# A graph layer with residual and normalizing: root, reciprocal and shift taken for two groups of nodes at once

## The chip, the cores and the metric

The kernel runs on one core of a Trainium2 chip. The metric is the device time of one execution in microseconds (us). A core has a matrix engine (PE; PEld is its loading of weights), a vector engine (DVE), a scalar engine (ACT), a general engine (POOL) and one that issues transfers (SP). Each runs its own list of instructions in order, and they wait for each other through semaphores: counters that one instruction raises and another waits for.

## The reference

There are 50,000 nodes with 96 features, and 50,000 edges sorted by destination. Two graph convolutions follow each other. Each takes, for every node, the maximum over its incoming edges of a message, adds the node's own row times a matrix and a bias, and applies a leaky ReLU. Then comes the part that the change touches: the second layer's output is added to the input and each row is normalized.

```python
def _egnn_conv(x, src, dst, edge_attr, W_msg, W_edge, W_root, b):
    msg = x[src] @ W_msg + edge_attr @ W_edge
    agg = jax.ops.segment_max(msg, dst, num_segments=x.shape[0])
    agg = jnp.where(jnp.isneginf(agg), 0.0, agg)
    return agg + x @ W_root + b
...
c1 = leaky_relu(_egnn_conv(X, ..., W1_msg, W1_edge, W1_root, b1))
c2 = leaky_relu(_egnn_conv(c1, ..., W2_msg, W2_edge, W2_root, b2))
...
y = x + c2
out = (y - mean(y)) / sqrt(var(y) + 1e-5)     # over the 96 features
```

## The kernel before

The work is cut into 98 groups of 512 nodes or edges: 128 partitions with 4 rows (`u`, of U = 4) each; the last group has 84 partitions. Two stages work on edges (up to about 1047 us of the trace); they find the messages' maxima. The third, the node stage, does both layers' node part and the normalizing, from about 1047 us to the end. The change lies in the node stage alone.

The order of the node stage is written out by hand. Each engine runs a loop over the groups, and in pass j it works at several groups at different points of a pipeline. I call DVE's pass j a step and ACT's pass j a body. "Even" and "odd" are the parity of j.

DVE's step j (function `step`, called by `body`) does, in this order:

- `lower` for group j-2 (L1112, tile c): the leaky ReLU of layer 2, the maximum of PE's result and ACT's scaled copy of it. It waits for ACT's `scale`.
- `add_x` for the same group (L982, tile y), in even steps only. The odd groups are added by POOL, which starts once `lower` is done.
- `invert` for group j-4 (L1133, tile rstd): the reciprocal of the standard deviation, 4 numbers in each partition. It waits for ACT's `root`.
- `take_stats` for group j-3 (L1119, tile stats), four instructions.
- `shift_means` for group j-4 (L1138, tile shift): one number in each partition, minus the mean of row 3 times its rstd.
- `normalize_left` for group j-4 (L1149, tile result): rows 0 to 2, three instructions.
- `leak1` for group j (L1105, tile c): the leaky ReLU of layer 1. It waits for ACT's `bias`.
- `moments` for group j-3 (L1127, tile mean_var): mean and variance from the stats, four instructions.

ACT's body j does `scale` for group j-2 (L1213, tile c), `root` for group j-4 (L1220, tile std), `clear_empty` for group j+2 (L1190, tile item_n, four instructions), `bias` for group j (L1206, tile biased), `normalize_right` for group j-5 (L1230, tile result, row 3) and `x_copy` for group j+18 (L1199, tile x_cols), as long as there is such a group. `root(j-4)` waits for `moments(j-4)`, which DVE does at the end of its step j-1.

PE runs a body ahead: in its own pass j it computes layer 1 of group j (L1062, L1066), transposes x for group j+18 (L1052) and computes layer 2 of group j-1 (L1076, L1080), whose last part waits for `leak1(j-1)`. POOL issues two gathers for each group (L1021), and adds x for odd groups (L982). SP loads x and stores the results (L1003).

Rings of buffers hold the tiles between engines: 6 for y, result, mean_var, shift and rstd, 2 for std and stats, 4 for c of layer 2.

## Time and profile before

| | |
|---|---|
| time, median of 3 runs | 1413.28 us (1411.29 to 1415.25) |
| profiled execution: its own time | 1410.87 us |
| profiled execution: its span | 1409.1 us |
| PE busy | 1114.8 us (79%) |
| DVE busy | 1149.0 us (82%) |
| ACT busy | 740.2 us (53%) |
| POOL busy | 1011.0 us (72%) |

The shares are means over three stages with different limits: ACT is at 53% over the whole and close to always busy in the node stage. The span lies within the execution's own time; 1.8 us lie around it. All times in the rows below are microseconds from the span's start, unless marked ns.

A row of the timeline names a start, a length, the engine, the line, the operation and its tiles. The length includes the time until the last element is written, so the next instruction of the same engine often starts before it is over. What one instruction takes from its engine is the distance between its start and the next one's.

### The profile page before, as it was taken

How to read it: one execution, taken by the hardware profiler on the slowest of the kernel's cores; microseconds unless marked ns; L12 is line 12 of the kernel's file. 1: busy time of each engine (PE TensorE's matmuls, PEld its weight loads, DVE VectorE, ACT ScalarE, POOL GpSimd, SP SyncE). 2: the span in 40 equal slices, each digit the busy share in tenths (PEclk: the TensorE clock that was granted, in tenths of full speed). 3: DMA queues.
4: the chain of work that ended last, by engine and by line, in shares of the span. 5: the costliest groups of instructions: out<-in, count | busy, mean ns of one | idle time of the engine just before them, and what ended most of it. 6: DMA issues, size and time to landing. Idle time of an engine off the chain costs nothing.

```text
span 1409.1 us, 22536 instructions
## 1 busy us (share of the span) xinstructions
PE 1114.8 (79%) x6096; PEld 718.7 (51%) x6096; DVE 1149.0 (82%) x3320; ACT 740.2 (53%) x1669; POOL 1011.0 (72%) x1048
## 2 busy tenths in 40 slices
PE   3777777775887848878877869888669999999995
PEld 1444444443665635555545445555246666666653
DVE  4799899997887757777778878877608999999998
ACT  1222222222655534444444435444259999999985
POOL 7777777777777757777777777777447777777762
PEclk9999899997999888999999989999879999999998
DMA  7556556554777656878787777777577777777662
GB/s 154 169 156 168 146 156 166 157 169 115 220 212 201 178 151 192 241 225 241 222 246 215 226 218 235 229 229 218 169 213 207 224 222 223 222 220 221 175 176 91
DMA packets 228097, 275.50 MB, mean 196 GB/s; under 512 B 95551, under 2 KB 168519, under 8 KB 227972
## 3 DMA queue, kind: packets, MB, share of 16 engines
q1 hardware_dynamic: 146602, 113.44, 27.6%
q0 software_dynamic: 38176, 77.02, 24.3%
q10 hardware_dynamic: 43194, 83.59, 15.8%
q8 instruction: 51, 0.84, 0.2%
q14 instruction: 74, 0.61, 0.2%
HBM read 171.09 MB, written 102.82 MB: 194 GB/s over the span
## 4 chain that ended last, share of the span: by engine, by line
DVE 14%; PE 10%; ACT 10%; DMA 10%; POOL 9%; issue 9%; ACTq 1%; SPq 0%; POOLq 0%; DVEq 0%
POOL item_b L766 9%; DMA item_b<-near,index_b 7%; ACT item_n L1190 3%; PE messages_b L793 3%; PE picked L208 3%; DVE c L1105 2%; DVE result L1149 2%; ACT biased L1206 2%; DVE stats L1119 2%; PE pre_b L783 2%; DVE y L982 2%; DVE c L1112 2%; PE pre_b L779 1%; ACT x_cols L1199 1%; PE rows_tb L801 1%
## 5 line engine op out<-in xcount | busy, mean ns | idle before, releaser
L399 POOL DMA_INDIRECT item<-in_x,src_all x392 | 383.8, 979 | 121.9 <-issue 118.4
L766 POOL DMA_INDIRECT item_b<-near,index_b x392 | 370.4, 945 | 129.0 <-issue 106.4
L1021 POOL DMA_INDIRECT item_n<-both,pair_first x196 | 200.5, 1023 | 61.0 <-issue 35.5
L227 DVE TENSOR_TENSOR_SCAN messages_b<-bars,messages_b 96x512 f32<-96x512 bf16 x98 | 125.8, 1284 | 95.7 <-PE messages_b L793 94.4
L227 DVE TENSOR_TENSOR_SCAN messages<-bars,messages 96x512 f32<-96x512 bf16 x98 | 125.9, 1285 | 72.1 <-issue 47.9
L208 PE MATMUL picked<-high,src_hot 128*128 128x196 bf16 x784 | 166.6, 263 | 10.6 <-DVE unused L216 10.6
L208 PE MATMUL picked<-low,src_hot 128*128 128x196 bf16 x784 | 164.8, 262 | 0.0
L914 ACT ACTIVATE lower_b<-pre_b,bias_low 96x512 f32<-96x512 f32 x98 | 66.9, 682 | 179.0 <-PE pre_b L783 178.3
L456 PE MATMUL hist<-cols_hot,rows_hot 125*128 125x392 bf16 x400 | 107.1, 397 | 55.5 <-DVE cols_hot L546 55.4
L1190 ACT ACTIVATE item_n<-item_n,filled 128x192 f32<-128x192 f32 x392 | 144.8, 441 | 10.3 <-DMA item_n<-both,pair_first 10.3
L216 DVE SCALAR_TENSOR_TENSOR unused<-iota,src_col,picked 128x196 bf16<-128x196 int16 x392 | 143.7, 402 | 0.5 <-PE picked L208 0.5
L196 ACT ACTIVATE src_hot<-src_row,row_of 128x512 bf16<-128x512 bf16 x196 | 130.1, 712 | 16.9 <-ACT feat L644 11.0
L651 ACT ACTIVATE rows_both<-rows_t 128x384 f32<-128x384 f32 x98 | 47.9, 489 | 169.9 <-PE rows_t L448 169.2
L783 PE MATMUL pre_b<-ident,item_b 128*96 128x128 f32 x392 | 66.5, 296 | 83.9 <-DMA item_b<-near,index_b 83.7
L1080 PEld LDWEIGHTS pre<-root,c 97*128 97x128 f32 (+1 forms) x784 | 94.8, 191 | 70.7 <-DVE c L1105 70.2
L783 PEld LDWEIGHTS pre_b<-ident,item_b 128*96 128x96 f32 x392 | 44.2, 133 | 158.3 <-DMA item_b<-near,index_b 136.2
L1080 PE MATMUL pre<-root,c 97*128 97x96 f32 (+1 forms) x784 | 110.4, 284 | 17.4 <-DVE c L1105 17.4
L439 PE MATMUL messages<-feat,w 128*96 128x512 f32 x196 | 114.3, 667 | 10.9 <-ACT feat L644 10.9
L232 DVE TENSOR_TENSOR_SCAN back<-bars,messages 96x512 f32<-96x512 bf16 x98 | 118.1, 1205 | 1.9 <-DVE messages L227 0.5
L232 DVE TENSOR_TENSOR_SCAN back_b<-bars,messages_b 96x512 f32<-96x512 bf16 x98 | 118.1, 1206 | 0.1
L779 PE MATMUL pre_b<-feat_b,root 96*96 96x512 f32 x196 | 102.9, 607 | 17.8 <-DMA feat_b<-src_side 17.8
L793 PE MATMUL messages_b<-feat_b,w 128*96 128x512 f32 x196 | 111.7, 654 | 4.1 <-DVE feat_b L834 4.0
(142 smaller groups left out, 2266.3 us busy)
## 6 DMA issues: line engine op xcount, KB each, us to landing
both<-rows_both ACTq DMA_DIRECT2D x97, 384.0 KB, 3.9
src_side<-feat ACTq DMA_DIRECT2D x97, 256.0 KB, 2.6
feat_b<-src_side SPq DMA_DIRECT2D x97, 256.0 KB, 4.4
near<-rows_both ACTq DMA_DIRECT2D x97, 192.0 KB
rows_both<-near SPq DMA_DIRECT2D x97, 192.0 KB
xs<-in_x SPq DMA_DIRECT2D x97, 192.0 KB, 3.1
out<-result SPq DMA_DIRECT2D x97, 192.0 KB, 3.1
src_row<-src_rows SPq DMA_DIRECT2D x98, 128.0 KB, 4.1
```

The source lines that it names most:

```text
L196: last = nc.scalar.activation(src_hot[m.pair][:, k, :], src_row[m.quad][:, :], ACT.Sign, bias=row_of[:, k:k + 1])
L208: last = nc.tensor.matmul(picked[:, u, 0:COLS2], src_hot[m.pair][:, k, u:GROUP:U], part[:, k:GROUPS:ROWS2, :], start=(k == 0 and part is h ...
L216: last = nc.vector.scalar_tensor_tensor(out=unused[:, u, :], in0=iota[:, 0:COLS2], scalar=src_col[:, bass.ds(m.index * U + u, 1)], in1=pic ...
L227: return nc.vector.tensor_tensor_scan(found, bars[:, bass.ds(g.start, g.width)], found, first, ALU.add, ALU.max)
L232: return nc.vector.tensor_tensor_scan(back[g.pair][:, 0:g.width][:, ::-1], bars[:, bass.ds(g.start + 1, g.width)][:, ::-1], messages[g.pai ...
L399: p.indirect_dma_start(item[g.slot][0:g.parts, u, 0:D], None, x[:, :], bass.IndirectOffsetOnAxis(ap=src_all[0:g.parts, g.index * U + u:g.i ...
L766: nc.gpsimd.indirect_dma_start(item[g.slot][0:g.parts, u, :], None, near[:, :], bass.IndirectOffsetOnAxis(ap=index[g.slot][0:g.parts, u:u ...
L783: last = nc.tensor.matmul(pre[g.pair][:, u:g.width:U], item[g.slot][0:g.parts, u, :], ident[0:g.parts, 0:g.parts], start=False, stop=(u == ...
L793: nc.tensor.matmul(messages[g.pair][:, 0:g.width], w2[:, :], feat[g.slot][:, 0:g.width], start=True, stop=True).then_inc(messages_ready, 1)
L1021: nc.gpsimd.indirect_dma_start(item[g.index % ITEMS][0:g.parts, 2 * h:2 * h + 2, :].rearrange("p u d -> p (u d)"), None, both[:, :], bass. ...
L1080: last = nc.tensor.matmul(to[0:g.parts, u, :], c1[g.pair][:, u, 0:g.parts], root2[:, :], start=False, stop=(u == U - 1))
L1190: last = s.activation(item[g.index % ITEMS][0:g.parts, u, :], item[g.index % ITEMS][0:g.parts, u, :], ACT.Copy, scale=filled[0:g.parts, ba ...
```

## The change

`root`, `invert` and `shift_means` no longer work on a group but on two: an even group and the odd one behind it (a "two"). Their tiles hold both groups, 8 numbers where there were 4 (shift: 2 where there was 1), in rings of 4 twos. `invert` and `shift_means` stand in odd steps of DVE only, `root` in odd bodies of ACT only. `normalize_left` moves from group j-4 to group j-5, `normalize_right` from j-5 to j-6, because the two's even group now waits for its odd one. The ends of the two loops are written to fit. The instructions of PE, POOL and SP stand as before.

```diff
@@ DVE
-                def invert(g):
-
-                    dve.wait_ge(std_ready, g.index + 1)
-                    v.reciprocal(rstd[g.index % RING][0:g.parts, :], std[g.pair][0:g.parts, :]).then_inc(rstd_ready, 1)
-
-                def shift_means(g):
-
-                    dve.wait_ge(rstd_ready, g.index + 1)
-                    v.scalar_tensor_tensor(out=shift[g.index % RING][0:g.parts, :],
-                                           in0=mean_var[g.index % RING][0:g.parts, LEFT:U, 0], scalar=-1.0,
-                                           in1=rstd[g.index % RING][0:g.parts, LEFT:U],
+                def invert(two):
+
+                    dve.wait_ge(std_ready, two + 1)
+                    v.reciprocal(rstd[two % TWOS][:, :], std[two % 2][:, :]).then_inc(rstd_ready, 1)
+
+                def shift_means(two):
+
+                    dve.wait_ge(rstd_ready, two + 1)
+                    v.scalar_tensor_tensor(out=shift[two % TWOS][:, :],
+                                           in0=mean_var[two % TWOS][:, LEFT::U, 0], scalar=-1.0,
+                                           in1=rstd[two % TWOS][:, LEFT::U],
                                            op0=ALU.mult, op1=ALU.mult).then_inc(shift_ready, 1)
...
-                def step(new, third, fourth, fifth):
+                def step(new, third, fourth, sixth):
 
                     if third:
                         lower(third)
                         if third.pair == 0:
                             add_x(dve, v, third)
-                    if fifth:
-                        invert(fifth)
+                    if sixth and sixth.pair == 0:
+                        invert(sixth.two)
                     if fourth:
                         take_stats(fourth)
-                    if fifth:
-                        shift_means(fifth)
-                        normalize_left(fifth)
+                    if sixth:
+                        if sixth.pair == 0:
+                            shift_means(sixth.two)
+                        normalize_left(sixth)
                     if new:
                         leak1(new)
                     if fourth:
                         moments(fourth)
 
                 def body(g):
-                    step(g, g.back(2), g.back(3), g.back(4))
+                    step(g, g.back(2), g.back(3), g.back(5))
...
-                for j in range(GROUPS, GROUPS + 4):
-                    step(None, *(Group(j - n) if j - n < GROUPS else None for n in (2, 3, 4)))
+                for j in range(GROUPS, GROUPS + 5):
+                    step(None, *(Group(j - n) if j - n < GROUPS else None for n in (2, 3, 5)))
@@ ACT
-                def root(g):
-                    act.wait_ge(var_ready, g.index + 1)
-                    if g.back(2):
-                        act.wait_ge(rstd_ready, g.index - 1)
-                    s.activation(std[g.pair][0:g.parts, :], mean_var[g.index % RING][0:g.parts, :, 1], ACT.Sqrt,
-                                 bias=eps[0:g.parts, :]).then_inc(std_ready, 1)
+                def root(two):
+                    act.wait_ge(var_ready, 2 * two + 2)
+                    if two >= 2:
+                        act.wait_ge(rstd_ready, two - 1)
+                    s.activation(std[two % 2][:, :], mean_var[two % TWOS][:, :, 1], ACT.Sqrt,
+                                 bias=eps[:, :]).then_inc(std_ready, 1)
...
                 def body(g):
                     if g.back(2):
                         scale(g.back(2))
-                    if g.back(4):
-                        root(g.back(4))
+                    if g.back(5) and g.pair == 1:
+                        root(g.back(5).two)
                     if g.on(2):
                         clear_empty(g.on(2))
                     bias(g)
-                    if g.back(5):
-                        normalize_right(g.back(5))
+                    if g.back(6):
+                        normalize_right(g.back(6))
                     if g.on(AHEAD):
                         x_copy(g.on(AHEAD))
 
@@
                 scale(Group(GROUPS - 2))
-                root(Group(GROUPS - 4))
+                normalize_right(Group(GROUPS - 6))
+                scale(Group(GROUPS - 1))
+                root(GROUPS // 2 - 2)
                 normalize_right(Group(GROUPS - 5))
-                scale(Group(GROUPS - 1))
-                for j in range(GROUPS - 3, GROUPS):
-                    root(Group(j))
-                    normalize_right(Group(j - 1))
+                normalize_right(Group(GROUPS - 4))
+                normalize_right(Group(GROUPS - 3))
+                root(GROUPS // 2 - 1)
+                normalize_right(Group(GROUPS - 2))
                 normalize_right(Group(GROUPS - 1))
```

DVE before, in one even step near the end of the loop and the beginning of the odd step behind it. A row is line, operation, output<-inputs with the buffers' numbers, and shape; c2 is `lower`, y is `add_x`, c1 is `leak1`:

```order
L1112 SCALAR_TENSOR_TENSOR c2_0<-pre2_0,c2_0 128x384
L982 TENSOR_TENSOR y0<-c2_0,xs0 128x384
L1133 RECIPROCAL rstd4<-std0 128x4
L1119 BN_STATS stats1<-y5 128x6 x4
L1138 SCALAR_TENSOR_TENSOR shift4<-mean_var4,rstd4 128x1
L1149 TENSOR_SCALAR result4<-y4,mean_var4,rstd4 128x96 x3
L1105 SCALAR_TENSOR_TENSOR c1_0<-pre1_2,bias1,biased0 96x512
L1127 BN_AGGR mean_var5<-stats1 128x2 x4
L1112 SCALAR_TENSOR_TENSOR c2_1<-pre2_1,c2_1 128x384
L1133 RECIPROCAL rstd5<-std1 128x4
L1119 BN_STATS stats0<-y0 128x6 x4
L1138 SCALAR_TENSOR_TENSOR shift5<-mean_var5,rstd5 128x1
```

DVE now, at the same place; the line numbers are those of the changed file:

```order
L1118 SCALAR_TENSOR_TENSOR c2_0<-pre2_0,c2_0 128x384
L988 TENSOR_TENSOR y0<-c2_0,xs0 128x384
L1125 BN_STATS stats1<-y5 128x6 x4
L1155 TENSOR_SCALAR result3<-y3,mean_var0,rstd0 128x96 x3
L1111 SCALAR_TENSOR_TENSOR c1_0<-pre1_2,bias1,biased0 96x512
L1133 BN_AGGR mean_var1<-stats1 128x2 x4
L1118 SCALAR_TENSOR_TENSOR c2_1<-pre2_1,c2_1 128x384
L1139 RECIPROCAL rstd1<-std1 128x8
L1125 BN_STATS stats0<-y0 128x6 x4
L1144 SCALAR_TENSOR_TENSOR shift1<-mean_var1,rstd1 128x2
L1155 TENSOR_SCALAR result4<-y4,mean_var1,rstd1 128x96 x3
```

The even step has lost its RECIPROCAL and its SCALAR_TENSOR_TENSOR of shift. The odd step still has both, 8 and 2 columns wide, behind the same two neighbours.

ACT before, two bodies (an even and an odd one, without `x_copy`, which has ended there) and the next body's `scale` (c2); std is `root`:

```order
L1213 ACTIVATE c2_2<-pre2_0 128x384
L1220 ACTIVATE std0<-mean_var4,eps 128x4
L1190 ACTIVATE item_n10<-item_n10,filled 128x192 x4
L1206 ACTIVATE biased0<-pre1_2,bias1_low 96x512
L1230 ACTIVATE result3<-y3,shift3,rstd3 128x96
L1213 ACTIVATE c2_3<-pre2_1 128x384
L1220 ACTIVATE std1<-mean_var5,eps 128x4
L1190 ACTIVATE item_n11<-item_n11,filled 128x192 x4
L1206 ACTIVATE biased1<-pre1_0,bias1_low 96x512
L1230 ACTIVATE result4<-y4,shift4,rstd4 128x96
L1213 ACTIVATE c2_0<-pre2_2 128x384
```

ACT now, at the same place:

```order
L1221 ACTIVATE c2_2<-pre2_0 128x384
L1198 ACTIVATE item_n10<-item_n10,filled 128x192 x4
L1214 ACTIVATE biased0<-pre1_2,bias1_low 96x512
L1238 ACTIVATE result2<-y2,shift1,rstd1 128x96
L1221 ACTIVATE c2_3<-pre2_1 128x384
L1228 ACTIVATE std0<-mean_var2,eps 128x8
L1198 ACTIVATE item_n11<-item_n11,filled 128x192 x4
L1214 ACTIVATE biased1<-pre1_0,bias1_low 96x512
L1238 ACTIVATE result3<-y3,shift1,rstd1 128x96
L1221 ACTIVATE c2_0<-pre2_2 128x384
```

The even body has lost its root; the odd body's root stands where it stood, and takes both groups (128x8). The results are a group older.

## Rows read from the trace of the kernel before

**Rows 1.** Windows: busy us, clock, traffic; 1100 to 1200 us.

```profile
core 0: us, PE busy (x) PEld busy (x) DVE busy (x) ACT busy (x) POOL busy (x), PEclk, DMA share, GB/s
1100.00:1200.00 100.00, 96.53 (x563) 65.46 (x563) 96.14 (x439) 95.86 (x254) 72.71 (x71) 1.00 0.75 223
```

**Rows 2.** Who waited for whom, 1100 to 1300 us.

```profile
engine line waited for: us in total, times, longest us
...
ACT std L1220 <- DVE mean_var L1127: 8.4, 28, 0.4
...
DVE c L1112 <- ACT c L1213: 5.0, 28, 0.2
```

**Rows 3.** Timeline of DVE: an even step, then an odd one.

```profile
start us, us, engine line op out<-in xcount [idle before <-releaser]
...
1200.18 0.56 DVE L1112 SCALAR_TENSOR_TENSOR c<-pre,c 128x384 f32<-128x384 f32 x1 [0.18 <-ACT c L1213]
1200.78 0.56 DVE L982 TENSOR_TENSOR y<-c,xs 128x384 f32<-128x384 f32 x1
1201.25 0.17 DVE L1133 RECIPROCAL rstd<-std 128x4 f32<-128x4 f32 x1
1201.34 0.71 DVE L1119 BATCH_NORM_STATS2 stats<-y 128x6 f32<-128x96 f32 x4
1201.96 0.14 DVE L1138 SCALAR_TENSOR_TENSOR shift<-mean_var,rstd 128x1 f32<-128x1 f32 x1
1202.02 0.80 DVE L1149 TENSOR_SCALAR result<-y,mean_var,rstd 128x96 f32<-128x96 f32 x3
...
1203.40 0.37 DVE L1127 BATCH_NORM_AGGREGATE mean_var<-stats 128x2 f32<-128x6 f32 x4
1203.69 0.52 DVE L1112 SCALAR_TENSOR_TENSOR c<-pre,c 128x384 f32<-128x384 f32 x1
1204.13 0.18 DVE L1133 RECIPROCAL rstd<-std 128x4 f32<-128x4 f32 x1
...
1204.85 0.46 DVE L1138 SCALAR_TENSOR_TENSOR shift<-mean_var,rstd 128x1 f32<-128x1 f32 x1
...
1206.09 0.75 DVE L1105 SCALAR_TENSOR_TENSOR c<-pre,bias,biased 96x512 f32<-96x512 f32 x1
...
1207.30 0.56 DVE L1112 SCALAR_TENSOR_TENSOR c<-pre,c 128x384 f32<-128x384 f32 x1 [0.18 <-ACT c L1213]
```

**Rows 4.** Timeline of ACT, the same two steps.

```profile
1200.05 0.29 ACT L1220 ACTIVATE std<-mean_var,eps 128x4 f32<-128x4 f32 x1
...
1203.03 0.48 ACT L1213 ACTIVATE c<-pre 128x384 f32<-128x384 f32 x1
1203.80 0.30 ACT L1220 ACTIVATE std<-mean_var,eps 128x4 f32<-128x4 f32 x1 [0.29 <-DVE mean_var L1127]
...
1205.39 0.67 ACT L1206 ACTIVATE biased<-pre,bias_low 96x512 f32<-96x512 f32 x1
...
1206.79 0.47 ACT L1213 ACTIVATE c<-pre 128x384 f32<-128x384 f32 x1
```

**Rows 5.** Timeline of PE, the same steps: layer 2's last part.

```profile
1203.54 1.13 PE L1080 MATMUL pre<-root,c 97*128 97x96 f32 x8 [0.24 <-DVE c L1105]
...
1206.89 1.13 PE L1080 MATMUL pre<-root,c 97*128 97x96 f32 x8
```

**Rows 6.** Timeline of POOL, the same odd step.

```profile
1204.29 1.00 POOL L982 TENSOR_TENSOR y<-c,xs 128x384 f32<-128x384 f32 x1 [0.89 <-DVE c L1112]
```

**Rows 7.** Timeline of ACT: an odd body after the last x_copy.

```profile
1345.91 0.30 ACT L1220 ACTIVATE std<-mean_var,eps 128x4 f32<-128x4 f32 x1 [0.48 <-DVE mean_var L1127]
```

**Rows 8.** Timeline of DVE at the stage's start, step 3.

```profile
1061.10 0.56 DVE L1112 SCALAR_TENSOR_TENSOR c<-pre,c 128x384 f32<-128x384 f32 x1
1061.58 0.73 DVE L1119 BATCH_NORM_STATS2 stats<-y 128x6 f32<-128x96 f32 x4
```

**Rows 9.** Timeline of ACT and DVE, body 4 and step 6.

```profile
1063.90 1.28 ACT L1220 ACT_TABLE_LOAD   x1
...
1072.05 0.56 DVE L1112 SCALAR_TENSOR_TENSOR c<-pre,c 128x384 f32<-128x384 f32 x1 [0.18 <-ACT c L1213]
```

**Rows 10.** Timeline of DVE at the stage's end, step 98 and step 100.

```profile
1396.59 0.52 DVE L1112 SCALAR_TENSOR_TENSOR c<-pre,c 128x384 f32<-128x384 f32 x1
...
1402.38 0.18 DVE L1133 RECIPROCAL rstd<-std 128x4 f32<-128x4 f32 x1 [0.37 <-ACT std L1220]
```

More of the change, by code:

```diff
@@ L59 @@
 ADD_AFTER = 6
+TWOS = 4
 LEFT = 3
@@ L80, in __init__ @@
         self.pair, self.pair_round = index % 2, index // 2
+        self.two = index // 2
         self.quad, self.quad_round = index % 4, index // 4
@@ L84, in __init__, with column @@
         self.start = index * GROUP
+    def column(self, u):
+        return self.pair * U + u
     def back(self, n):
@@ L952, in build_gnn @@
             stats = [sb(f"stats{n}", [P, U, 6]) for n in range(2)]
-            mean_var = [sb(f"mean_var{n}", [P, U, 2]) for n in range(RING)]
-            std = [sb(f"std{n}", [P, U]) for n in range(2)]
-            shift = [sb(f"shift{n}", [P, 1]) for n in range(RING)]
-            rstd = [sb(f"rstd{n}", [P, U]) for n in range(RING)]
+            mean_var = [sb(f"mean_var{n}", [P, 2 * U, 2]) for n in range(TWOS)]
+            std = [sb(f"std{n}", [P, 2 * U]) for n in range(2)]
+            shift = [sb(f"shift{n}", [P, 2]) for n in range(TWOS)]
+            rstd = [sb(f"rstd{n}", [P, 2 * U]) for n in range(TWOS)]
             eps = sb("eps", [P, 1])
@@ L1126, in moments @@
                     for u in range(U):
-                        last = v.bn_aggr(mean_var[g.index % RING][0:g.parts, u, :], stats[g.pair][0:g.parts, u, :])
+                        last = v.bn_aggr(mean_var[g.two % TWOS][0:g.parts, g.column(u), :], stats[g.pair][0:g.parts, u, :])
                     last.then_inc(var_ready, 1)
-                def invert(g):
-                    dve.wait_ge(std_ready, g.index + 1)
-                    v.reciprocal(rstd[g.index % RING][0:g.parts, :], std[g.pair][0:g.parts, :]).then_inc(rstd_ready, 1)
-                def shift_means(g):
-                    dve.wait_ge(rstd_ready, g.index + 1)
-                    v.scalar_tensor_tensor(out=shift[g.index % RING][0:g.parts, :],
-                                           in0=mean_var[g.index % RING][0:g.parts, LEFT:U, 0], scalar=-1.0,
-                                           in1=rstd[g.index % RING][0:g.parts, LEFT:U],
+                def invert(two):
[6 more added lines that the diff above has]
+                                           in1=rstd[two % TWOS][:, LEFT::U],
                                            op0=ALU.mult, op1=ALU.mult).then_inc(shift_ready, 1)
                 def normalize_left(g):
-                    dve.wait_ge(rstd_ready, g.index + 1)
+                    dve.wait_ge(rstd_ready, g.two + 1)
                     if g.back(RING):
@@ L1150, in normalize_left @@
                                                y[g.index % RING][0:g.parts, u, :],
-                                               mean_var[g.index % RING][0:g.parts, u, 0:1],
-                                               rstd[g.index % RING][0:g.parts, u:u + 1], ALU.subtract, ALU.mult)
+                                               mean_var[g.two % TWOS][0:g.parts, g.column(u), 0:1],
+                                               rstd[g.two % TWOS][0:g.parts, g.column(u):g.column(u) + 1],
+                                               ALU.subtract, ALU.mult)
                     last.then_inc(left_ready, 1)
-                def step(new, third, fourth, fifth):
+                def step(new, third, fourth, sixth):
                     if third:
@@ L1214, in scale @@
                                  scale=SLOPE).then_inc(scaled_ready, 1)
-                def root(g):
-                    act.wait_ge(var_ready, g.index + 1)
-                    if g.back(2):
-                        act.wait_ge(rstd_ready, g.index - 1)
-                    s.activation(std[g.pair][0:g.parts, :], mean_var[g.index % RING][0:g.parts, :, 1], ACT.Sqrt,
-                                 bias=eps[0:g.parts, :]).then_inc(std_ready, 1)
+                def root(two):
[4 more added lines that the diff above has]
+                                 bias=eps[:, :]).then_inc(std_ready, 1)
                 def normalize_right(g):
-                    act.wait_ge(shift_ready, g.index + 1)
+                    act.wait_ge(shift_ready, g.two + 1)
                     if g.back(RING):
@@ L1230, in normalize_right @@
                         last = s.activation(result[g.index % RING][0:g.parts, u, :], y[g.index % RING][0:g.parts, u, :],
-                                            ACT.Identity, bias=shift[g.index % RING][0:g.parts, u - LEFT:u - LEFT + 1],
-                                            scale=rstd[g.index % RING][0:g.parts, u:u + 1])
+                                            ACT.Identity, bias=shift[g.two % TWOS][0:g.parts, g.pair:g.pair + 1],
+                                            scale=rstd[g.two % TWOS][0:g.parts, g.column(u):g.column(u) + 1])
                     last.then_inc(right_ready, 1)
```

## The prediction

> **What bounds the kernel now.** The change touches only the node stage, so I read that stage and not the page's shares of the whole. The first view is the busy time by windows [rows 1]: from 1100 to 1200 us PE, DVE and ACT are each busy for 96 us of 100, PE's granted clock is 1.00 throughout, and POOL is busy for 73. Three engines stand almost level, so busy shares don't name the bound. The waits do, and there are two that form a ring [rows 2]: ACT's root waits for DVE's moments 28 times in 200 us, and DVE's `lower` waits for ACT's scaled copy 28 times in the same 200 us. Each is once in 7.12 us, that is once in two groups.
>
> The timeline shows where [rows 3, 4]. In a period of 7.12 us (1200.18 to 1207.30):
>
> - DVE starts the even step's `lower` at 1200.18 and ends that step's moments at 1203.40 + 0.37 = 1203.77. That is 3.59 us without a gap.
> - ACT's root of the odd body starts at 1203.80, after 0.29 us of idling. From there to the end of the next even body's scale, 1206.79 + 0.47 = 1207.26, ACT runs without a gap: 3.46 us.
> - DVE's next even `lower` starts at 1207.30, after 0.18 us of idling.
>
> 3.59 + 0.03 + 3.46 + 0.04 = 7.12. This ring sets the pace. What lies beside it has slack. ACT's even body is over early (its next scale starts at 1203.03, and root stands until 1203.80). DVE's odd step is fed by ACT: its `leak1` starts at 1206.09, 0.03 after `bias` ended (1205.39 + 0.67 = 1206.06). PE has 0.24 us of idle time ahead of its layer 2 in one of two passes and none in the other, which takes 1206.89 - 1203.54 = 3.35 us [rows 5]. So PE could go at 6.70 us a pair, and not faster. After the last `x_copy` ACT's bodies are shorter, but the same root still waits for the same moments, 0.48 us there [rows 7].
>
> **The root that goes is not on the ring.** The root that remains, in the odd body, waits for the second group of its two. That is group j-4, whose moments end DVE's even step j-1: the very wait of now. Dropping the even body's root therefore gives ACT 0.19 us more idle time per pair and nothing else. Anyone who counts ACT's saving, half of its roots, counts it in vain.
>
> **What the ring does lose** lies in DVE's even step. From starts to starts [rows 3]:
>
> - the reciprocal at 1201.25, stats at 1201.34: 0.09 us
> - shift at 1201.96, the results at 1202.02: 0.06 us
>
> Both go from every even step: 0.15 us. The lengths in the rows, 0.17 and 0.14, are not what they take; the next instruction starts inside them. Would the one behind close up? Stats in an even step reads POOL's y of the step before (odd group), not the y that DVE has just added, so it waits for nothing. The nearest row of stats directly behind a long instruction is step 3 of the stage's start [rows 8]: `lower` to stats is 0.48, where `lower` to reciprocal is 1204.13 - 1203.69 = 0.44. That would leave 0.11 of the 0.15. The other end is the full 0.15, and nothing in the rows gives more. For ACT's root with 8 columns in place of 4 there is no row; the rows bound it by 0 and by its whole length again, 0.30. I take 0.005, since much wider instructions differ little by their width: 384 columns take 0.47, 512 take 0.67 (0.20 for 128 columns, 0.0016 each) [rows 4]. I take 0.15 - 0.005 = 0.145 per even step.
>
> The Trainium skill prices this otherwise. Its page "VectorE: DVE Perf Modes", section on the TRN2 errata, gives a VectorE instruction on SBUF 58 cycles and its elements at 0.96 GHz, some 65 ns for the reciprocal and 61 for the shift, 0.126 us together. By an estimate from that page the loop would gain a sixth less, and the sum below would be about 1 us higher.
>
> How often: even steps from 6 (`lower` at 1072.05 [rows 9]) to 98 (1396.59 [rows 10]) are 47. 47 x 0.145 = 6.8 us.
>
> **What does not change in the odd step.** Its shift takes 0.46 instead of 0.14 [rows 3]. It starts at 1204.85, while POOL's add runs from 1204.29 to 1205.29 [rows 6], and ends 0.02 after it; in the even step, with no add, it takes 0.14. The paired shift is kept in exactly this step, so the stall stays. It is covered by the wait for `bias`. The reciprocal's further 4 columns fall under the same cover. If the cover were gone, the 0.32 of the stall would be paid once per pair, but it would be paid before as well.
>
> The Trainium skill's page "SBUF — State Buffer", section "SBUF: two separate sides", says that VectorE and GpSimd lock a shared pair of ports against each other. The trace agrees (0.46 against 0.14). The sum is the same with and without that rule.
>
> **Normalizing a group later.** Results are stored one body later, and the buffers of `result` are reused one step later too, so that margin is unchanged. `y` is tighter: its buffer is refilled by the add for six groups on, in step j+8, and was last read in body j+5, now in body j+6. Two steps, some 7 us less a body's last part, remain. SP's queue holds each store between loads of x that are needed many groups later; a store that waits one body longer delays the next load by less than a step. I cost all this at nothing. If the y margin had gone, the price would be a wait in `add_x` on the ring.
>
> **Start of the stage.** The first root comes in body 5 instead of 4 and brings a table load of 1.28 us [rows 9]. In body 4 ACT had no wait to hide it; in the odd body 5 it covers the wait for moments (0.29), a root less has been done (0.19), and a first `normalize_right` falls away. Bounds: 0 and 1.0 us gained; I take 0.6.
>
> **End of the stage.** In step 100 DVE waits 0.37 us for a root in the kernel before [rows 10], and that wait goes with its reciprocal and shift (0.15). After the last moments, however, both groups' left parts remain instead of one: + 0.80. Net + 0.3.
>
> **Sum**: -6.8 - 0.6 + 0.3 = -7.1 us. The profiled execution took 1410.87 us (its span 1409.1), so the changed one would take 1403.8. That execution was 2.4 us below the median of 1413.28; against the median the same difference gives 1406.2 us.
>
> **The rivals.**
>
> 1. *The slots don't close up.* DVE's instructions have gaps behind them that the short ones fill, as `lower` to the dependent y is 0.59 although its length is 0.52 to 0.56. If the removed ones were such fillers, the even step would shorten by 0 to 0.05 per pair, 0 to 2.4 us in all, and with start and end the time would be about 1411.5 on the scale of the median. For it: the 0.04 of rows 8. Against it: stats and the left results depend on nothing recent.
>
> 2. *The wider root on the ring.* If ACT's root goes by its columns, it grows by 0.30 [rows 4], and as the ring passes through just this one (not the one that goes), each pair is longer by 0.30 - 0.15 = 0.15 us: 47 x 0.15 = +7, less 0.3 from start and end, 1420 us. It decides from a growth of 0.15 on. Against it: the 0.0016 us per column worked out above. The same side would be reached if the reciprocal grew beyond the cover in the odd step.
>
> 3. *Another ring takes over half-way*, for example POOL's, whose gathers and add leave 0.89 us of waiting per pair [rows 6], or PE's 6.70. From 7.12 to 6.97 neither is touched, PE's floor being 0.27 away. If half the gain were lost: -3.5 us, 1409.8.
>
> 4. *More than forecast*: the start gives its full 1.0 and the odd step gets shorter as well: 1404.
>
> **Chances.** The forecast with 4: 0.77. Rival 1: 0.12. Rival 2: 0.05. Rival 3: 0.06. A measurement of this kernel tells about 0.3%, 4.2 us, from no change; so faster means below 1409.0. The forecast's own spread (0.11 to 0.15 per pair, and the scatter of 2 us in the three runs) is 1403 to 1409. Faster: the forecast nearly whole and a part of rival 3, 0.78. Same: rival 1 and most of rival 3, 0.16. Slower: 0.06. The range takes in rival 3 and most of rival 1: 1402 to 1411.5.
>
> **What would show it.** In the changed profile the distance between two even `lower` should be 6.97 to 6.98 us in place of 7.12, and 0.15 less than now after the last `x_copy`. Root should be waiting for moments as often as now (28 times in 200 us, slightly more), for about 0.48 us each: 0.29 and the 0.19 of the root that has gone. DVE's wait for ACT's scale should stay near 0.18, since both ways round the odd step keep their length. From y to stats should be 0.47 (full gain) or more (rival 1). The 128x8 root should take 0.30; 0.45 or more is rival 2. The odd step's shift should still take 0.46. The forecast is wrong if the period stays at 7.12, or if `add_x` on DVE or POOL begins to wait for a result of ACT.

## The result

The changed kernel takes 1405.14 us in the median of 4 runs (1403.70 to 1405.94); the kernel before, timed beside it, 1412.63 us (1411.29 to 1415.25). The ratio is 0.9946, with a 95% interval of 0.9933 to 0.9959. It is faster by 7.5 us or 0.54%: little, but the whole interval lies below 1. Forecast were 1406.2 us and a difference of -7.1. The profiled execution took 1405.10 us, its span 1403.1.

The busy time by windows, which answers to [rows 1]:

```profile
core 0: us, PE busy (x) PEld busy (x) DVE busy (x) ACT busy (x) POOL busy (x), PEclk, DMA share, GB/s
1100.00:1200.00 100.00, 98.21 (x575) 66.66 (x575) 96.11 (x415) 94.88 (x245) 74.06 (x72) 1.00 0.77 227
```

PE is busier in the same 100 us (98.21 for 96.53) and has done more matmuls (575 for 563); DVE is as busy as before with fewer instructions (415 for 439). The stage runs faster, and DVE's share has not fallen. That fits a pace that still hangs on DVE, but a share doesn't show it; the experiments do.

The waits, which answer to [rows 2]:

```profile
engine line waited for: us in total, times, longest us
...
PEld pre L1086 <- DVE c L1111: 34.4, 57, 0.8
...
ACT std L1228 <- DVE mean_var L1133: 10.7, 29, 0.5
...
DVE c L1118 <- ACT c L1221: 5.1, 29, 0.2
PE pre L1086 <- DVE c L1111: 0.2, 1, 0.2
```

The two waits of the ring are both still there, 29 times each in 200 us instead of 28. ACT's is longer by the root that it no longer does (0.37 a time instead of 0.30), DVE's is the same 0.18. PE's matmuls waited for `leak1` 28 times before and do so once now. The loading of their weights still waits for it in each pass, 57 times in 200 us as before.

DVE's timeline, the first and the last row of an even step, an odd step and then an even one; it answers to [rows 3]:

```profile
start us, us, engine line op out<-in xcount [idle before <-releaser]
...
1197.80 0.56 DVE L1118 SCALAR_TENSOR_TENSOR c<-pre,c 128x384 f32<-128x384 f32 x1 [0.17 <-ACT c L1221]
...
1200.90 0.36 DVE L1133 BATCH_NORM_AGGREGATE mean_var<-stats 128x2 f32<-128x6 f32 x4
1201.19 0.52 DVE L1118 SCALAR_TENSOR_TENSOR c<-pre,c 128x384 f32<-128x384 f32 x1
1201.63 0.20 DVE L1139 RECIPROCAL rstd<-std 128x8 f32<-128x8 f32 x1
1201.75 0.69 DVE L1125 BATCH_NORM_STATS2 stats<-y 128x6 f32<-128x96 f32 x4
1202.36 0.44 DVE L1144 SCALAR_TENSOR_TENSOR shift<-mean_var,rstd 128x2 f32<-128x2 f32 x1
...
1203.59 0.75 DVE L1111 SCALAR_TENSOR_TENSOR c<-pre,bias,biased 96x512 f32<-96x512 f32 x1
...
1204.80 0.56 DVE L1118 SCALAR_TENSOR_TENSOR c<-pre,c 128x384 f32<-128x384 f32 x1 [0.18 <-ACT c L1221]
1205.39 0.56 DVE L988 TENSOR_TENSOR y<-c,xs 128x384 f32<-128x384 f32 x1
1205.86 0.73 DVE L1125 BATCH_NORM_STATS2 stats<-y 128x6 f32<-128x96 f32 x4
1206.51 0.81 DVE L1155 TENSOR_SCALAR result<-y,mean_var,rstd 128x96 f32<-128x96 f32 x3
1207.24 0.74 DVE L1111 SCALAR_TENSOR_TENSOR c<-pre,bias,biased 96x512 f32<-96x512 f32 x1
```

In the even step y to `leak1` now takes 1207.24 - 1205.39 = 1.85 us. Before, it took 1202.74 - 1200.78 = 1.96, by [rows 3] and this row of the kernel before:

```profile
1202.74 0.74 DVE L1105 SCALAR_TENSOR_TENSOR c<-pre,bias,biased 96x512 f32<-96x512 f32 x1
```

The odd step's shift still takes 0.44, up to the end of POOL's add (1201.79 + 0.99 = 1202.78, in POOL's timeline).

ACT's timeline, which answers to [rows 4]:

```profile
1201.30 0.30 ACT L1228 ACTIVATE std<-mean_var,eps 128x8 f32<-128x8 f32 x1 [0.36 <-DVE mean_var L1133]
1201.50 1.48 ACT L1198 ACTIVATE item_n<-item_n,filled 128x192 f32<-128x192 f32 x4
1202.89 0.67 ACT L1214 ACTIVATE biased<-pre,bias_low 96x512 f32<-96x512 f32 x1
...
1204.29 0.47 ACT L1221 ACTIVATE c<-pre 128x384 f32<-128x384 f32 x1
```

The root with 8 columns takes 0.30, as it did with 4. From its start to the end of the next even scale ACT needs 1204.29 + 0.47 - 1201.30 = 3.46 us, as before. DVE's half, from its even `lower` to the end of that step's moments, is 1200.90 + 0.36 - 1197.80 = 3.46 instead of 3.59. With 0.04 at either handing over the ring is 3.46 + 0.04 + 3.46 + 0.04 = 7.00, the distance from 1197.80 to 1204.80.

**Where the time went**, by two starts of an even `lower` of DVE in the changed kernel, step 6 and step 98, which answer to [rows 9, 10]:

```profile
1071.84 0.52 DVE L1118 SCALAR_TENSOR_TENSOR c<-pre,c 128x384 f32<-128x384 f32 x1
...
1390.74 0.52 DVE L1118 SCALAR_TENSOR_TENSOR c<-pre,c 128x384 f32<-128x384 f32 x1
```

| stretch of the profiled execution | before | after | difference | forecast |
|---|---|---|---|---|
| to the first even `lower` (step 2) | 1058.29 | 1058.90 | +0.61 | 0 |
| step 2 to step 6 | 13.76 | 12.94 | -0.82 | -0.6 |
| step 6 to step 98, 46 pairs | 324.54 | 318.90 | -5.64 | -6.7 |
| step 98 to the end of the span | 12.51 | 12.36 | -0.15 | +0.2 |
| span | 1409.1 | 1403.1 | -6.0 | -7.1 |

The first row is no effect of the change: up to there both kernels do the same. In the one profile of each kernel here the first even `lower` came between 1057.3 and 1063.0 us. The second row is no clean measure of the change either: in the profiles of the kernels with the pairing it is 12.85 to 13.67, and 16.80 in e2_even_root, where PE's granted clock was 0.69 from 1060 to 1070 us and 1.00 in the kernels before and after. So a time carries up to some microseconds that the loop doesn't make, and in the experiments I read the distance of two even `lower` beside the time. It is measured over 33 to 36 pairs of the steady part (about 1090 to 1327 us), and over 5 or 6 pairs of the part after the last `x_copy` (1340 to 1385 us).

### The profile page after: what moved, and what is told of

It is laid out like the page before. It is cut to its first block, busy times and chain, and to the rows that moved or that the text cites. A ratio compares the mean times of both kernels' runs of the same rounds, so it can differ in the third digit from the quotient of the medians.

```text
span 1403.1 us, 22340 instructions
## 1 busy us (share of the span) xinstructions
PE 1107.4 (79%) x6096; PEld 715.6 (51%) x6096; DVE 1142.5 (81%) x3222; ACT 728.8 (52%) x1620; POOL 1008.9 (72%) x1048
## 4 chain that ended last, share of the span: by engine, by line
PE 21%; DVE 11%; DMA 10%; POOL 9%; issue 8%; ACT 3%; ACTq 0%; SPq 0%; POOLq 0%; DVEq 0%
POOL item_b L772 8%; DMA item_b<-near,index_b 8%; PE pre L1086 6%; PE messages_b L799 3%; DVE c L1111 3%; DVE stats L1125 3%; PE picked L214 2%; PE pre L1068 2%; DVE result L1155 2%; PE pre_b L789 2%; PE pre L1082 2%; PE pre_b L785 1%; ACT item_n L1198 1%; PE rows_tb L807 1%; DVE messages_b L233 1%
## 5 line engine op out<-in xcount | busy, mean ns | idle before, releaser
L445 PE MATMUL messages<-feat,w 128*96 128x512 f32 x196 | 109.3, 641 | 10.9 <-ACT feat L650 10.9
```

## The experiments

All were timed against the kernel before: e1 to e4 beside each other on one chip, e5, v0, v1 and v2 on a second, e6, v3 and v4 on a third. The kernel before took 1411.9, 1411.6 and 1413.0 us there in the median, so times of different sets compare to about 1 us, and the ratios and distances are the better measure. "Distance" is that of two even `lower`, read from one profile of each.

| kernel | distance, steady | distance, late | time, us | ratio to before (95%) |
|---|---|---|---|---|
| before | 7.124 | 6.825 | 1412.6 | 1 |
| changed | 7.002 | 6.703 | 1405.1 | 0.9946 (0.9933 to 0.9959) |
| e1_even_dve | 7.128 | 6.828 | 1411.2 | 0.9995 (0.9983 to 1.0006) |
| e2_even_root | 7.005 | 6.708 | 1406.2 | 0.9963 (0.9950 to 0.9977) |
| e3_odd_root | 7.178 | 6.913 | 1413.4 | 1.0012 (1.0000 to 1.0025) |
| e4_later_only | 7.124 | 6.824 | 1412.9 | 1.0007 (0.9993 to 1.0022) |
| e5_even_reciprocal | 7.052 | 6.760 | 1408.7 | 0.9981 (0.9970 to 0.9992) |
| e6_odd_reciprocal | 7.003 | 6.707 | 1408.4 | 0.9966 (0.9952 to 0.9981) |
| v0_before_same_move | 6.872 | 6.853 | 1401.7 | 0.9929 (0.9912 to 0.9946) |
| v1_root_behind_clear | 6.557 | 6.502 | 1390.2 | 0.9841 (0.9825 to 0.9858) |
| v2_moments_early | 6.755 | 6.672 | 1397.0 | 0.9902 (0.9883 to 0.9921) |
| v3_ring_open_even_root | 6.714 | 6.510 | 1396.7 | 0.9885 (0.9869 to 0.9902) |
| v4_ring_open_even_dve | 6.693 | 6.640 | 1396.6 | 0.9891 (0.9861 to 0.9922) |

My theory was the ring of the prediction: DVE's even step, then ACT's odd body. Its rivals were ACT's saving and the later normalizing.

### e1_even_dve: put the two back into DVE's even step

```diff
                     if sixth and sixth.pair == 0:
                         invert(sixth.two)
+                    elif sixth:
+                        v.reciprocal(spare_out[0][:, :], spare_in[:, :])
...
                         if sixth.pair == 0:
                             shift_means(sixth.two)
+                        else:
+                            v.scalar_tensor_tensor(out=spare_out[1][:, 0:1], in0=spare_in[:, 0:1], scalar=-1.0,
+                                                   in1=spare_in[:, 1:2], op0=ALU.mult, op1=ALU.mult)
```

> The changed kernel, and in each even step of DVE a reciprocal of 4 columns and a product of 1 column stand again where the removed ones stood, on tiles that nobody reads. Theory (the ring runs through DVE's even step): the distance between two even lower goes from 7.00 back to 7.12 us, 47 x 0.123 = 5.8 us in all, and the time from 1405 to about 1411. Rival (the gain comes from ACT's missing root, or from normalizing a group later): 1405, distance 7.00.

Measured: distance 7.128, 1411.2 us. Two small instructions of DVE take the whole gain back, though ACT's root is still gone and both normalizings are still a group later.

### e2_even_root: put the root back into ACT's even body

```diff
                     if g.back(5) and g.pair == 1:
                         root(g.back(5).two)
+                    elif g.back(5):
+                        s.activation(spare_out[0][:, :], spare_in[:, :], ACT.Sqrt, bias=eps[:, :])
```

> The changed kernel, and in each even body of ACT a root of 4 columns stands again where the removed one stood, on tiles that nobody reads. Theory (the even root lies in ACT's slack): nothing, 1405, distance of two even lower 7.00; ACT's wait for the moments falls from 0.36 by about 0.2 a time. Rival (the gain comes from ACT's missing root): half of the 6 to 7 us or all of it is lost, 1408 to 1412.

Measured: distance 7.005, 1406.2 us. The profiled execution took 1411.4, for it lost some 4 us at the start of the stage, as said above; its loop from step 6 to step 98 took 319.00 us, against 318.90 in the changed kernel. The root costs nothing. The wait of the odd root pays for it (10.7 in the changed kernel):

```profile
ACT std L1231 <- DVE mean_var L1135: 5.3, 29, 0.3
```

That is 0.18 a time instead of 0.37. Half of ACT's roots were saved, and the loop got nothing of it.

### e3_odd_root: one root more in ACT's odd body

```diff
                     if g.back(5) and g.pair == 1:
                         root(g.back(5).two)
+                        s.activation(spare_out[0][:, :], spare_in[:, :], ACT.Sqrt, bias=eps[:, :])
```

> The changed kernel, and in each odd body of ACT one root of 4 columns more stands behind the real one, on tiles that nobody reads. Theory (the ring runs through ACT's odd body): each pair is longer by what a root takes, 0.20, distance 7.20, the time 47 x 0.20 = 9.4 us above the changed kernel's, 1414 to 1415. Rival (DVE alone sets the pace, ACT has slack in both bodies): 1405.

Measured: distance 7.178 in the steady part and 6.913 in the late one, 1413.4 us: +0.18 and +0.21 per pair. That is a little less than the 0.20 expected. Same instruction, same engine, the other body: here it costs about the 0.19 that it takes from its start to ACT's next one. DVE now also waits visibly for `bias` in the odd step:

```profile
DVE c L1113 <- ACT biased L1217: 7.1, 28, 0.3
```

### e4_later_only: the lag without the pairing

```diff
                     if fifth:
                         shift_means(fifth)
-                        normalize_left(fifth)
+                    if sixth:
+                        normalize_left(sixth)
...
-                    if g.back(5):
-                        normalize_right(g.back(5))
+                    if g.back(6):
+                        normalize_right(g.back(6))
```

> The kernel before with one part of the change: both normalizings one group later, root, reciprocal and shift still for each group. Theory: the loop keeps its 7.12, and start and end together move the time by less than 1 us: 1412 to 1413.5. Rival (the lag itself gives the gain, by taking a wait away): 1405 to 1408.

Measured: distance 7.124, 1412.9 us, ratio 1.0007. The waits of the ring are those of before to the digit:

```profile
ACT std L1221 <- DVE mean_var L1127: 8.4, 28, 0.4
...
DVE c L1112 <- ACT c L1214: 5.0, 28, 0.2
```

The lag neither gives nor costs anything in the loop, and by the time at most 0.2%.

### e5_even_reciprocal: what each of the two was worth

The edit is the first half of e1_even_dve, the reciprocal alone.

> The changed kernel with only the reciprocal of 4 columns standing again in DVE's even step, on tiles that nobody reads, and no product. The prediction gave the reciprocal 0.09 and the shift 0.06 of the 0.15; the loop gave 0.12. Theory (the shift gave 0.03 only): distance 7.09, 4.2 us above the changed kernel, 1409 to 1410. Rival (both gave less in proportion): distance 7.07, 3.3 us above.

Measured: distance 7.052, 1408.7 us. Both expectations missed. The reciprocal is worth 7.052 - 7.002 = 0.05, and the shift 7.128 - 7.052 = 0.076; I had it the other way round. The time alone is 3.6 us above the changed kernel's, where 0.05 in each of 46 pairs makes 2.3; it would have spoken for the rival. DVE's timeline of e5_even_reciprocal shows where the 0.05 comes from:

```profile
1092.48 0.56 DVE L990 TENSOR_TENSOR y<-c,xs 128x384 f32<-128x384 f32 x1
1092.96 0.17 DVE L1173 RECIPROCAL spare_out<-spare_in 128x4 f32<-128x4 f32 x1
1093.05 0.71 DVE L1127 BATCH_NORM_STATS2 stats<-y 128x6 f32<-128x96 f32 x4
1093.67 0.79 DVE L1157 TENSOR_SCALAR result<-y,mean_var,rstd 128x96 f32<-128x96 f32 x3
1094.38 0.74 DVE L1113 SCALAR_TENSOR_TENSOR c<-pre,bias,biased 96x512 f32<-96x512 f32 x1
```

Behind the reciprocal the stats take 0.71 in their row, and 0.62 from their start to the result's. Directly behind the wide y, in the changed kernel, it is 0.73 and 0.65. So taking the reciprocal away gives its 0.09 and costs 0.03 behind it. And the three results take 0.71 to 0.73 to the next start; the difference of 0.01 to 0.02 there makes the rest. Why the results take longer isn't shown.

### e6_odd_reciprocal: one reciprocal more in DVE's odd step

```diff
                         invert(sixth.two)
+                        v.reciprocal(spare_out[0][:, :], spare_in[:, :])
```

> The changed kernel, and in each odd step of DVE a reciprocal of 4 columns more, behind the real one, on tiles that nobody reads. Theory (the odd step has slack: its leak1 waits for ACT's bias, and its shift waits for POOL's add anyway): distance of two even lower stays 7.00, the time 1404 to 1406. Rival (DVE as a whole sets the pace, an instruction costs the same in either step): +0.05 to 0.09 per pair, 1407.5 to 1409.5. After the last x_copy the slack is smaller, and some of the 8 pairs there may lose up to 0.1 each under either theory.

Measured: distance 7.003 and 6.707 late: nothing, in either part. The time, 1408.4, came out over the expected 1406 and in the rival's range; the distance, and not the time, decides against the rival. The stage from step 6 to step 98 takes 1394.03 - 1075.09 = 318.94 us in its profile, against 318.90 in the changed kernel; in this profile the further microseconds lie ahead of it, the first even `lower` coming at 1062.14. All six runs took 1407.4 or more and all four of the changed kernel less than 1406; whether the others were late in the same place, no trace shows. DVE's timeline:

```profile
1204.99 0.12 DVE L1172 RECIPROCAL spare_out<-spare_in 128x4 f32<-128x4 f32 x1
1205.03 0.71 DVE L1127 BATCH_NORM_STATS2 stats<-y 128x6 f32<-128x96 f32 x4
1205.66 0.39 DVE L1146 SCALAR_TENSOR_TENSOR shift<-mean_var,rstd 128x2 f32<-128x2 f32 x1
1205.97 0.80 DVE L1157 TENSOR_SCALAR result<-y,mean_var,rstd 128x96 f32<-128x96 f32 x3
```

The shift starts later and takes 0.39 instead of 0.44, up to the end of POOL's add at 1205.03 + 1.00 = 1206.03: the stall behind that add swallows the reciprocal. The same instruction costs 0.05 per pair in the even step (e5_even_reciprocal) and nothing in the odd one.

### v1_root_behind_clear: open the ring

```diff
                 def body(g):
                     if g.back(2):
                         scale(g.back(2))
-                    if g.back(5) and g.pair == 1:
-                        root(g.back(5).two)
                     if g.on(2):
                         clear_empty(g.on(2))
+                    if g.back(5) and g.pair == 1:
+                        root(g.back(5).two)
                     bias(g)
...
-                    if sixth and sixth.pair == 0:
-                        invert(sixth.two)
                     if fourth:
                         take_stats(fourth)
+                    if sixth and sixth.pair == 0:
+                        invert(sixth.two)
```

> The changed kernel with the ring cut open: ACT's root stands behind clear_empty in the odd body (1.4 us later), and DVE's invert behind take_stats in the odd step (0.6 us later). Theory: ACT no longer waits for the moments, the ring of DVE's even step and ACT's odd body is gone, and the pace falls to the next bound, PE's 6.70 or a little above: distance of two even lower 6.70 to 6.78 in place of 7.00, over 35 pairs 8 to 10 us, the time 1395 to 1398. Rival (DVE's own work is the bound already and the ring only looks like one): 1404 to 1406.

Measured: distance 6.557, 1390.2 us, ratio 0.9841. That is 15 us below the changed kernel and better than either expectation: I held 6.70 for PE's floor. The windows of v1_root_behind_clear:

```profile
1100.00:1200.00 100.00, 100.00 (x613) 71.96 (x612) 98.94 (x443) 100.00 (x262) 73.76 (x78) 1.00 0.80 245
```

Its waits from 1100 to 1300 us have one of ACT for the moments left, where the changed kernel had 29:

```profile
ACT std L1228 <- DVE mean_var L1133: 0.3, 1, 0.3
```

PE's timeline of it:

```profile
1202.07 1.07 PE L1086 MATMUL pre<-root,c 97*128 97x96 f32 x8
1202.98 1.02 PE L1068 MATMUL pre<-x_cols,root 96*96 96x512 f32 x2
...
1205.36 1.03 PE L1086 MATMUL pre<-root,c 97*128 97x96 f32 x8
1206.23 1.02 PE L1068 MATMUL pre<-x_cols,root 96*96 96x512 f32 x2
```

The eight matmuls of layer 2's last part take 0.91 and 0.87 us to the next start here. In the changed kernel they take 0.97 (1204.39 to 1205.36), and PE's pass 3.36 where it is 3.29 here. What I had read as PE's own pace was a pass fed just in time. The row of the kernel before that the prediction left out shows it: in the pass in which its matmuls show no idle time, the loading of their weights had waited for `leak1`, which ended at 1206.09 + 0.75 = 1206.84:

```profile
1206.89 0.97 PEld L1080 LDWEIGHTS pre<-root,c 97*128 97x128 f32 x8 [0.45 <-DVE c L1105]
```

### v0_before_same_move: open it without the pairing

The edit is that of v1_root_behind_clear, on the kernel before.

> The kernel before, without the change, with the same move as in v1_root_behind_clear: root behind clear_empty, invert behind take_stats, for each group. Theory: the ring is gone here too; DVE, with a reciprocal and a product more per pair (0.12 us), is the next bound, distance 6.75 to 6.87, the time 1400 to 1403; pairing is then worth 0.05 to 0.12 per pair. Rival (the ring can't be opened without the pairing): 1410 to 1413.

Measured: distance 6.872, 1401.7 us, ratio 0.9929, at the upper end of what was expected. By the distance the move alone gives more than the pairing alone in the steady part (7.002), but less in the late one (6.853 against 6.703); from step 6 to step 98 it took 315.63 us against 318.90. The intervals of the two ratios overlap.

With the move the pairing is worth 6.872 - 6.557 = 0.315 per pair, two and a half times the 0.123 without it and far more than the 0.05 to 0.12 expected. Most of the surplus is no gift of the open ring: the move had made the even step dearer. DVE's even step in v0_before_same_move:

```profile
1204.51 0.16 DVE L1133 RECIPROCAL rstd<-std 128x4 f32<-128x4 f32 x1
1204.70 0.16 DVE L1138 SCALAR_TENSOR_TENSOR shift<-mean_var,rstd 128x1 f32<-128x1 f32 x1
1204.79 0.85 DVE L1149 TENSOR_SCALAR result<-y,mean_var,rstd 128x96 f32<-128x96 f32 x3
1205.56 0.74 DVE L1105 SCALAR_TENSOR_TENSOR c<-pre,bias,biased 96x512 f32<-96x512 f32 x1
```

The reciprocal takes 0.19 to the next start, the shift 0.09 and the results 0.77, where they took 0.09, 0.06 and 0.72 in the kernel before [rows 3]. The reciprocal now stands directly ahead of the shift, which reads what it writes. The pairing takes 0.19 + 0.09 and the 0.05 of the results out of the even step, and that is the 0.315. Two like them that depend on nothing are worth 0.136 with the ring open (v4_ring_open_even_dve) and 0.126 with it closed (e1_even_dve).

### v2_moments_early: open it on DVE's side

```diff
                         take_stats(fourth)
+                        moments(fourth)
...
                         leak1(new)
-                    if fourth:
-                        moments(fourth)
```

> The changed kernel with DVE's moments right behind its stats, ahead of shift, normalize_left and leak1, in every step; root and invert stay where they are. Theory: the root's wait ends 1.4 us earlier, so the ring is gone as well; DVE may stand some 0.1 us a step for its own stats, and leak1 comes 0.3 later: distance 6.75 to 6.90, the time 1397 to 1402. Rival (leak1 later makes PE late, which then sets the pace): 1405 or more.

Measured: distance 6.755, 1397.0 us. The ring is open here too: ACT waits for the moments 5 times in 200 us, 1.7 us in all. It is less than v1_root_behind_clear gives, since DVE stands before its moments until its own stats are done:

```profile
1202.54 0.68 DVE L1125 BATCH_NORM_STATS2 stats<-y 128x6 f32<-128x96 f32 x4
1203.37 0.38 DVE L1133 BATCH_NORM_AGGREGATE mean_var<-stats 128x2 f32<-128x6 f32 x4
```

That is 0.83 from start to start where stats takes 0.61 to 0.65: some 0.2 in each step.

### v3_ring_open_even_root and v4_ring_open_even_dve: what bounds the open ring

The edits are those of e2_even_root and e1_even_dve, on v1_root_behind_clear.

> The kernel v1_root_behind_clear (distance 6.56), and in each even body of ACT a root of 4 columns again, on tiles that nobody reads. Theory (with the ring open ACT's own work is the bound: it is busy for 100 us of 100): the root that cost nothing in e2_even_root costs its 0.20 here, distance 6.75, 35 pairs x 0.2 = 7 us, the time about 1397. Rival (DVE or PE is the bound): distance 6.56 to 6.60, 1390 to 1392.

Measured: distance 6.714, 1396.7 us. The root that cost 0.003 in e2_even_root costs 0.157 here.

> The kernel v1_root_behind_clear (distance 6.56), and in each even step of DVE a reciprocal of 4 columns and a product of 1 column again, on tiles that nobody reads. Theory (ACT's own work is the bound, DVE has about 0.07 to spare): distance 6.56 to 6.63 in the steady part, and 0.12 more per pair in the 8 pairs after the last x_copy, the time 1391 to 1394. Rival (DVE is the bound): distance 6.68, 1396.

Measured: distance 6.693, 1396.6 us: +0.136. This is the rival's number. So DVE was no less at its limit than ACT in v1_root_behind_clear; that ACT alone was the bound is wrong. In the steady part they stand about level, for either engine's load shows in the pace. In the late one, without `x_copy`, they don't: there the even root costs 6.510 - 6.502 = 0.008 and DVE's two 6.640 - 6.502 = 0.138. Busy shares don't name the bound here either: PE's share was 100.00 too in v1_root_behind_clear, and it was so in v3 and v4, which are slower. Whether PE has anything left at 6.557 wasn't tried. With the even root back DVE begins to wait for ACT, as the waits of v3_ring_open_even_root have it:

```profile
DVE rstd L1141 <- ACT std L1231: 5.8, 28, 0.2
```

With the ring open the shift's stall behind POOL's add is no longer covered. In v1_root_behind_clear the odd step runs without a wait for `bias`, and the shift takes 1203.70 - 1203.46 = 0.24 to the next start, where it takes 0.06 with no add beside it [rows 3]:

```profile
1203.24 0.19 DVE L1139 RECIPROCAL rstd<-std 128x8 f32<-128x8 f32 x1
1203.46 0.31 DVE L1144 SCALAR_TENSOR_TENSOR shift<-mean_var,rstd 128x2 f32<-128x2 f32 x1
1203.70 0.80 DVE L1155 TENSOR_SCALAR result<-y,mean_var,rstd 128x96 f32<-128x96 f32 x3
```

POOL's add ends at 1202.76 + 0.99 = 1203.75 there. To keep the shift clear of it would be the next thing to try; no run did.

## Why the prediction was right, point by point

**The ring.** It was right. DVE's even step (e1_even_dve) and ACT's odd body (e3_odd_root) lie on it. ACT's even body (e2_even_root) and DVE's odd step (e6_odd_reciprocal) don't. Taking ACT's root out of its place opens it (v1_root_behind_clear).

**The root that goes gives nothing.** Right: 0.003 per pair when it is put back. ACT's wait for the moments was forecast at 0.48 a time and is 0.37. I had added the whole root's 0.19 to the wait and forgotten that the ring itself gets shorter by 0.12: only 0.07 of it is left to wait, on top of 0.30. With DVE's two put back (e1_even_dve) the wait is 13.7 us in 28 times, 0.49 each.

**0.145 per even step** was too much; it is 0.123, 5.6 us instead of 6.7 over 46 pairs. The term that was mis-sized is the one that takes the two gaps of 0.09 and 0.06 as what the removal gives. [Rows 8] had the hint: stats behind a wide instruction start 0.04 later than a reciprocal does. It stood as the lower end of the range (0.11), and the measured value lies near it. The form was not quite that one: stats started where the reciprocal had (0.47 behind y), and took 0.03 longer to the next start instead. The estimate from the Trainium skill's page "VectorE: DVE Perf Modes" (0.126 in all) came nearer in sum, against 0.122 from the change and 0.126 from e1_even_dve. It did not in its parts: it prices the two almost alike, 0.065 and 0.061, where the runs give 0.05 and 0.076.

**The wider root and reciprocal.** The root took 0.30 with 8 columns and with 4; rival 2 is out. The reciprocal takes 0.12 to the next start instead of 0.09, in the odd step, where it is covered; the stats behind it take 0.61 there instead of 0.62.

**The odd step's cover.** Right: one more reciprocal there cost nothing. Part of the cover is the shift's own stall, which took the reciprocal up before the wait for `bias` was reached (e6_odd_reciprocal). That the stall would be paid if the cover were gone is right too: 0.18 of it is, in v1_root_behind_clear.

**Normalizing later.** Costed at nothing, and e4_later_only has it at nothing.

**Start and end of the stage.** The start's 0.82 is near the 0.6, but between two single profiles: e3_odd_root and e5_even_reciprocal, which have the pairing, took 13.67 and 13.47 from step 2 to step 6, and e4_later_only, which hasn't, 13.58. So neither the 0.6 nor its reasons are shown. The end was forecast at +0.3, with step 98's own 0.145 to be taken off, and gave -0.15. The wait in step 100 goes with the whole distance from the moments to the reciprocal, more than the 0.37 in the row, and three left results take 0.72 from start to start and not the 0.80 of their row. I had warned against lengths and used one here.

**PE's floor of 6.70** was wrong, by 0.14 at least. It took a pass without idle time in the rows of the matmuls for PE's own pace, and left out that the loading of their weights waited for `leak1` in both passes. It decided nothing in the sum, since the pace stayed above; it misled the expectation for v1_root_behind_clear.

**Rivals 1 and 3** are out: the gain from the even step is there by 85%, and no other ring took over. Rival 4 is out as well: the odd step got no shorter, and the start gave less than its full 1.0. That the total came within a microsecond is partly luck: the loop gave 1.0 us less than its term. By the profiled execution -6.0 was measured against -7.1 forecast, and in the -6.0 there are +0.6 from ahead of step 2. The medians differ by -7.5.

## What to carry to other kernels

Where two engines wait for each other once in a period, follow the ring from start to start around both waits and split every saving by where it lies on it. An instruction saved off the ring was worth nothing here (0.003 per pair for ACT's root), one on it at most the distance from its start to the next (0.18 of 0.19 for the root, 0.05 of 0.09 for DVE's reciprocal). If the ring passes through a result that isn't needed at once, moving its taker behind other work of the same engine can open it, and that gave more in the steady part than making the ring's work smaller (0.252 per pair in v0_before_same_move, 0.122 in the change). Only with the ring open did ACT's saving count (0.157 against 0.003). Look also at what the moved instruction then stands next to: directly ahead of one that reads its result it cost 0.10 more. The pace that an engine keeps when no wait is shown for it is no floor: it may still be fed just in time.

## What the runs showed of the hardware

- In DVE's even step four stats take 0.65 us to the next start behind an add of 384 columns (the changed kernel) and 0.62 behind a reciprocal of 4 (e5_even_reciprocal). So this reciprocal was worth less than its own 0.09, namely 0.05.
- A reciprocal takes 0.09 (4 columns) or 0.12 (8) to the next start when the stats follow, and 0.19 or 0.22 when the shift follows, which reads its result (v0_before_same_move, v1_root_behind_clear). The shift then starts 0.03 after the reciprocal's row ends.
- The product of two SBUF tiles (shift) ends with POOL's add where the two meet, wherever it starts: it ends 0.02 after the add in the changed kernel (0.44 long), in e6_odd_reciprocal (0.39) and in v1_root_behind_clear (0.31). In v3_ring_open_even_root, where it starts as the add ends (1204.65 + 1.00 in POOL's timeline), it takes 0.16:

```profile
1205.66 0.16 DVE L1146 SCALAR_TENSOR_TENSOR shift<-mean_var,rstd 128x2 f32<-128x2 f32 x1
```

- PE's eight matmuls against four fresh sets of weights take 0.87 to 0.97 us to the next start. They start 0.05 us after `leak1` has ended in the kernels before and after, and take 0.97. In v1_root_behind_clear they start 0.12 after it in one pass (1201.20 + 0.75 = 1201.95, then 1202.07) and take 0.91, and 0.20 after it in the other (1204.42 + 0.74 = 1205.16, then 1205.36) and take 0.87. That the loading of weights causes this wasn't tried.
